# A decoder layer on eight cores: softmax row sums on TensorE alone, weights of the first projections in halves, and new orders

## What was changed

- `ADDED` goes; with `CHAINS` empty, units 0 to 2 sum each of their four key tiles with a matmul group against ones, and GpSimd has no `add` jobs.
- The four loads of 512 KB with a group's query and key weights (`QK`) become eight of 256 KB (`WQ`, `WK`), each with a semaphore and a split of its own. All load numbers shift: 0 to 3 are `WQ`, 4 to 7 `WK`, then `V`, `V`, `KV2` and so on.
- The lists of all five engines are in new orders, with other banks. There are 29 `warm` matmuls in both; 6 stood between the last product of the cross-attention and the first `up` before, 12 do after.
- A tiled unit (3, 7) takes its bank at its first AV in place of its first R.

```diff
-ADDED = (0, 1, 2)
+CHAINS = {}
...
-LOADS = ([("QK", 0), ("QK", 1), ("V", 0), ("V", 1), ("QK", 2), ("QK", 3), ("KV2", 0), ("O", 0), ("O", 1),
-          ("Q2", 0), ("Q2", 1), ("F", 0), ("F", 1), ("O2", 0), ("O2", 1)] + [("F", i) for i in range(2, CHUNKS)])
+LOADS = ([("WQ", g) for g in range(GROUPS)] + [("WK", g) for g in range(GROUPS)]
+         + [("V", 0), ("V", 1), ("KV2", 0), ("O", 0), ("O", 1), ("Q2", 0), ("Q2", 1), ("F", 0), ("F", 1), ("O2", 0), ("O2", 1)]
+         + [("F", i) for i in range(2, CHUNKS)])
 LOAD = {name: n for n, name in enumerate(LOADS)}
+HALVES = 2 * GROUPS
 PLACES = 9
 FFN_RING = [4, 5, 8, 6, 7, 0, 1, 2, 3]
-FIRST_PLACE = {"QK": 0, "V": 4, "O": 6, "KV2": 8, "Q2": 0, "O2": 2}
+FIRST_PLACE = {"WQ": 0, "WK": 0, "V": 4, "O": 6, "KV2": 8, "Q2": 0, "O2": 2}
...
-    warm.2@0 warm.16@7 warm.10@0 warm.9@1 warm.7@0 warm.1@1 warm.11@0 warm.4@1 warm.14@0 warm.0@1 warm.3@0 warm.5@7 warm.8@0 warm.12@1 warm.6@0
-    xT.0.1@1 warm.17@0 warm.13@2 warm.15@7 xT.0.0@6 xT.0.3@0 xT.0.2@2 Q.0@7 K.0@1 K.1@0 M.0.0@1234 Q.1@5 Q.2@2 M.0.1@1367 V.2@0 V.0@3 turn.0@0
...
-    Q.5@0 Q.7@2 turn.4@1 S.4.0@4567 S.4.1@0123 M.5.0@7654 M.5.1@0123 Q.6@4 AV.4.0@7 R.4.0 M.6.0@0125 AV.4.1 R.4.1 R.4.2 AV.4.2 R.4.3 AV.4.3
-    turn.5@6 S.5.0@0123 M.6.1@4567 S.5.1@0123 AV.5.0@5 AV.5.1 R.5.0 M.7.0@7632 R.5.1 AV.5.2 R.5.2 AV.5.3 R.5.3 turn.6@4 S.6.0@0123 M.7.1@4675
...
-    Wo.1.1.3 warm.24@0 warm.27@1 warm.26@0 warm.25@7 warm.28@5 xT.2.0@0 warm.23@1 xT.2.1@1 up.0@02 up.1@76 up.2@1 down.0@34 up.3 down.1 up.4
...
+    warm.14@0 warm.5@6 warm.17@4 warm.27@3 warm.24@4 warm.3@7 warm.22@6 warm.23@4 warm.8@4 warm.26@6 warm.2@3 xT.0.0@1 warm.7@5 xT.0.1@3 xT.0.2@6 Q.0@5
+    xT.0.3@2 Q.1@4 K.0@7 Q.2@3 M.0.0@5260 K.1@1 M.0.1@4072 K.2@5 M.1.0@3046 V.1@2 M.1.1@1640 V.2@5 turn.0@2 Q.3@0 S.0.0@1234 V.3@7 S.0.1@1234 turn.1@5
+    V.0@0 S.1.0@2345 AV.0.0@0 AV.0.1 AV.0.2 R.0.0 S.1.1@4567 AV.1.0@1 R.0.1 AV.0.3 R.0.3 R.1.0 M.2.0@3647 AV.1.1 R.0.2 R.1.1 R.1.2 AV.1.2 AV.1.3 R.1.3
...
+    AV.4.0@7 R.4.0 AV.4.1 AV.4.2 M.6.0@1264 R.4.2 R.4.1 AV.4.3 R.4.3 S.5.0@0123 warm.19@4 M.6.1@6754 S.5.1@0123 AV.5.0@6 AV.5.1 R.5.1 M.7.0@3402 R.5.2
+    R.5.3 AV.5.2 R.5.0 AV.5.3 turn.6@4 S.6.0@0123 M.7.1@4567 S.6.1@0123 AV.6.0@7 AV.6.1 R.6.3 turn.7@6 S.7.0@0123 AV.6.2 R.6.2 R.6.1 R.6.0 AV.6.3
...
+    xT.2.1@3 warm.21@2 warm.12@6 warm.15@5 up.0@51 up.1@36 up.2@7 up.3 down.0@20 up.4 down.1 up.5 up.6 down.2 up.7 up.8 down.3 down.4 down.5 up.9 down.6
+    up.10 down.7 down.8 up.11 up.12 down.9 up.13 down.10 down.11 up.14 up.15 down.12 down.13 down.14 down.15
...
-    norm.3 high.xT.0.1 norm.2 high.xT.0.0 high.xT.0.3 high.xT.0.2 high.Q.0 high.K.0 loadH.3 loadH.2 ctxH loadH.9 high.K.1 high.Q.2 high.Q.1
...
+    loadH.0 norm.2 high.xT.0.0 high.xT.0.1 high.xT.0.2 loadH.1 norm.3 loadH.4 high.xT.0.3 high.Q.0 high.Q.1 loadH.2 high.K.0 high.Q.2 loadH.9 high.K.1
...
-    root.1 root.3 root.0 root.2 loadL.2 bo.0 loadL.6 add.0.1 loadL.10 add.0.2 add.1.1 add.1.2 loadL.13 loadL.7 add.2.1 outL.0 add.2.2 outL.1
-    bo.1 loadL.11 loadL.8 outL.2 root.4 root.5 loadL.14 loadL.12 loadL.16 loadL.18 outL.5 outL.4 loadL.15 outL.6 root.6 root.7 loadL.23 loadL.27
-    loadL.28 b2.1 b2.0
+    root.2 root.0 root.1 loadL.0 root.3 loadL.6 loadL.10 loadL.8 loadL.7 loadL.17 bo.1 loadL.11 bo.0 loadL.12 outL.0 loadL.13 outL.1 outL.2 root.5 root.4
+    loadL.14 loadL.16 loadL.22 outL.5 outL.4 loadL.19 outL.6 loadL.15 root.6 root.7 b2.1 b2.0 loadL.25 loadL.23 loadL.27 loadL.31
...
-    x.1 x.0 x.3 x.2 dma.0 masks dma.1 bias.0 ctx dma.3 dma.4 dma.2 dma.9 dma.6 dma.7 dma.10 dma.8 bias.1 dma.5 dma.12 dma.11 dma.13 dma.16
...
+    x.2 x.0 x.1 dma.0 x.3 dma.1 dma.6 dma.4 dma.5 dma.2 dma.10 dma.8 dma.9 ctx dma.3 bias.2 dma.7 masks bias.0 dma.12 dma.13 dma.17 dma.11 dma.14 bias.1
...
-                older = load_before(LOADS[n])
+                older = [other for other in load_before(LOADS[n]) if landing_of(other) == landing_of(LOADS[n]) or width_of(LOADS[n]) == WIDE]
                 if older and older[-1][0] == "F":
                     sp.wait_ge(h_used, older[-1][1] + 1)
                 elif older:
-                    sp.wait_ge(g_full, max(FULL[item] for item in users_of(older[-1])))
-                sp.dma_start(raw(LOADS[n]), weights[n]).then_inc(w_loaded[place_of(LOADS[n])], DMA)
+                    sp.wait_ge(g_full, max(FULL[item] for other in older for item in users_of(other)))
+                source = halves[n] if n < HALVES else weights[n - HALVES]
+                sp.dma_start(raw(LOADS[n]), source).then_inc(w_loaded[landing_of(LOADS[n])], DMA)
...
-            def add_probabilities(u, k):
-                pool.wait_ge(s_done, max(EXPS["exp", u, j] for j in ((0, 1) if k == 1 else (k,))))
-                if k == 1:
-                    if u - 1 in ADDED:
-                        wait_weighed(pool, ("R", u - 1))
-                    pool.tensor_tensor(P_sum[:, :, :], PT[:, slot(u, 0), :, :], PT[:, slot(u, 1), :, :],
-                                       ALU.add).then_inc(p_added, 1)
-                else:
-                    pool.wait_ge(p_added, ADDS["add", u, 1])
-                    pool.tensor_tensor(P_sum[:, :, :], P_sum[:, :, :], PT[:, slot(u, k), :, :],
-                                       ALU.add).then_inc(p_added, 1)
...
             def sum_rows(u, k):
                 wait_probabilities(u, k)
                 q0 = first_query(u, k)
-                four_heads(BANK["O", u][0], SHARE + q0, SHARE - q0, lambda h: ones[:, :],
-                           lambda h: PT[:, slot(u, k), h, q0:SHARE], False, k == KT - 1).then_inc(weighed, 1)
-
-            def sum_added(u):
-                bank = BANK["O", u][0]
-                wait_probabilities(u, KT - 1)
-                four_heads(bank, SHARE, SHARE, lambda h: ones[:, :], lambda h: PT[:, slot(u, KT - 1), h, :], False, False)
-                pe.wait_ge(p_added, ADDS["add", u, 2])
-                four_heads(bank, SHARE, SHARE, lambda h: ones[:, :], lambda h: P_sum[:, h, :], False, True).then_inc(weighed, 1)
+                end = SHARE if k not in CHAINS.get(u, ()) else first_query(u, CHAINS[u][1])
+                four_heads(BANK["O", u][0], SHARE + q0, end - q0, lambda h: ones[:, :],
+                           lambda h: PT[:, slot(u, k), h, q0:end], False, closes(("R", u, k))).then_inc(weighed, 1)
...
```

More of the change, by code:

```diff
@@ L74, in place_of, with start_of, width_of, landing_of @@
     return FIRST_PLACE[kind] + i
+def start_of(name):
+    return DIM if name[0] == "WK" else 0
+def width_of(name):
+    return DIM if name[0] in ("WQ", "WK") else WIDE
+def landing_of(name):
+    return PLACES + name[1] if name[0] == "WK" else place_of(name)
 def words(text):
@@ new lines @@
+    M.2.1@5762 K.3@3 K.4@2 warm.0@4 turn.2@0 S.2.0@4567 M.3.0@3120 v2.2@3 M.3.1@7065 S.2.1@1234 AV.2.0@6 AV.2.1 K.6@7 turn.3@5 S.3.0@1234 AV.2.2 R.2.1
+    R.2.0 AV.2.3 S.3.1@2345 AV.3.0.0@0 R.2.3 R.3.1.0 AV.3.1.0 AV.3.0.1@1 AV.3.1.1 R.2.2 R.3.2.1 R.3.2.0 AV.3.2.0 R.3.0.0 R.3.3.0 AV.3.2.1 R.3.1.1 R.3.3.1
+    AV.3.3.1 AV.3.3.0 R.3.0.1 Wo.0.1.0@7 Wo.0.1.1 Wo.0.1.2 Wo.0.0.0@5 Wo.0.1.3 Wo.0.0.1 Wo.0.0.2 Wo.0.0.3 K.5@1 v2.3@3 K.7@6 v2.0@7 xT.1.1@5 xT.1.0@2
+    v2.1@3 Q.4@1 warm.28@7 warm.1@7 M.4.0@7530 M.4.1@1426 Q.5@0 Q.7@5 M.5.0@3476 warm.4@0 turn.4@2 M.5.1@3012 S.4.0@4567 Q.6@1 turn.5@0 S.4.1@3456
@@ new lines @@
+    AV.4.0@7 R.4.0 AV.4.1 AV.4.2 M.6.0@1264 R.4.2 R.4.1 AV.4.3 R.4.3 S.5.0@0123 warm.19@4 M.6.1@6754 S.5.1@0123 AV.5.0@6 AV.5.1 R.5.1 M.7.0@3402 R.5.2
+    R.5.3 AV.5.2 R.5.0 AV.5.3 turn.6@4 S.6.0@0123 M.7.1@4567 S.6.1@0123 AV.6.0@7 AV.6.1 R.6.3 turn.7@6 S.7.0@0123 AV.6.2 R.6.2 R.6.1 R.6.0 AV.6.3
+    AV.7.0.1@4 AV.7.0.0@5 S.7.1@0123 R.7.0.0 AV.7.1.1 R.7.1.1 R.7.1.0 AV.7.1.0 R.7.2.1 R.7.0.1 R.7.3.1 AV.7.2.1 AV.7.3.1 Wo.1.1.0@3 Wo.1.0.0@6 Wo.1.0.1
+    Wo.1.1.1 Wo.1.0.2 Wo.1.0.3 sum.1.1 Wo.1.1.2 Wo.1.1.3 warm.11@5 warm.20@1 warm.13@0 warm.9@6 warm.10@0 warm.16@5 warm.6@1 warm.25@7 warm.18@1 xT.2.0@0
@@ L106 @@
[L106 to L109, removed]
@@ L110 @@
-    high.xT.2.1 gelu.0 gelu.1 gelu.2 gelu.3 gelu.4 loadH.24 gelu.5 gelu.6 gelu.7 gelu.8 gelu.9 loadH.26 loadH.25 loadH.27 gelu.10 loadH.28
-    gelu.11 gelu.12 gelu.13 gelu.14 gelu.15
+    loadH.0 norm.2 high.xT.0.0 high.xT.0.1 high.xT.0.2 loadH.1 norm.3 loadH.4 high.xT.0.3 high.Q.0 high.Q.1 loadH.2 high.K.0 high.Q.2 loadH.9 high.K.1
+    loadH.8 ctxH high.K.2 spread.0 high.Q.3 loadH.17 exp.0.1 exp.0.0 loadH.13 exp.0.3 exp.0.2 spread.1 exp.1.0 exp.1.1 exp.1.2 exp.1.3 high.K.3 high.K.4
+    spread.2 exp.2.1 outH.0 exp.2.0 take.v2.2 exp.2.2 exp.2.3 spread.3 exp.3.1 exp.3.0 high.K.6 exp.3.2 exp.3.3 outH.1 outH.2 outH.3.1 outH.3.0 take.v2.3
@@ new lines @@
+    high.K.5 high.K.7 high.xT.1.1 high.xT.1.0 take.v2.0 take.v2.1 high.Q.4 high.Q.5 high.Q.7 spread.4 exp.4.1 exp.4.0 spread.5 high.Q.6 exp.4.3 exp.4.2
+    exp.5.0 exp.5.1 exp.5.3 exp.5.2 spread.6 outH.4 exp.6.0 exp.6.1 exp.6.3 exp.6.2 outH.5 spread.7 exp.7.0 exp.7.1 exp.7.3 exp.7.2 loadH.20 outH.7.0
```

(125 more changed lines are left out.)

27 lines of the change are left out of this document (9 added, 18 removed).

## The computation

```python
x = x + attn(layernorm(x))        # 16 heads of 32, 512 keys: (softmax(q k' / sqrt(32)) v) wo' + bo
x = x + xattn(layernorm(x), ctx)  # causal, q = x Wq', k, v = ctx Wkv', 128 latent columns, 512 keys
x = x + ffn(layernorm(x))         # gelu(x proj1' + b1) proj2' + b2, 512 -> 2048 -> 512
# x: (4, 512, 512) float32, ctx: (4, 1601, 128) of which the first 512 rows are keys
```

## Where the time went without the edit

| what | value |
|---|---|
| time, median of 3 runs | 191.42 us |
| span of the profiled execution, slowest core (core 0) | 188.2 us (cores: 183.0 to 188.2) |
| TensorE busy | 174.1 us (93%) |
| VectorE, ScalarE, GpSimd busy | 121.4, 76.6, 67.8 us |
| core 0, 0 to 12 us: TensorE busy, DMA share | 8.73 us, 0.80 |
| core 0, 12 to 24 us: TensorE busy | 11.98 us |
| core 0, 24 to 27 us: TensorE busy | 1.24 us |
| core 0, 27 to 30 us: TensorE busy | 2.94 us |
| core 0, 99 to 104 us: granted clock | 0.66 |
| core 0, 139 to 144 us: granted clock | 0.74 |
| core 1, both stretches: granted clock | 1.00 |

### Its profile

One profiled execution on the slowest core, in us unless ns is written; L12 is line 12 of the kernel. 1 busy time (PEld: TensorE's weight loads), 2 busy tenths in 40 slices (PEclk: granted clock), 3 DMA queues, 4 the chain that ended last, 5 costly groups with the idle time before them and its releaser, 6 DMA issues.

```text
span 188.2 us, 4557 instructions; the slowest of 8 cores (183.0 to 188.2 us)
## 1 busy us (share of the span) xinstructions
PE 174.1 (93%) x1924; PEld 138.2 (73%) x1924; DVE 121.4 (65%) x265; ACT 76.6 (41%) x122; POOL 67.8 (36%) x50
## 2 busy tenths in 40 slices
PE   4999969999999899999998988999889999999993
PEld 4887837776577567876785756677779998998981
DVE  1699559678938665277675778537656773766333
ACT  5074250850472955436243573743152113281100
POOL 3320505592196579711045220841200000549300
PEclk9999999999999999999996999999969999999999
DMA  6898995000810000027060300000530546410003
GB/s 135 269 304 282 245 308 164 5 0 0 275 63 3 0 5 3 0 14 318 6 203 24 115 5 0 3 3 3 160 118 0 166 180 213 157 71 2 0 0 111
DMA packets 6211, 18.51 MB, mean 98 GB/s; under 512 B 816, under 2 KB 1200, under 8 KB 6192
## 3 DMA queue, kind: packets, MB, share of 16 engines
q1 hardware_dynamic: 5904, 18.09, 30.6%
q10 hardware_dynamic: 288, 0.14, 0.3%
HBM read 17.71 MB, written 0.52 MB: 97 GB/s over the span
## 4 chain that ended last, share of the span: by engine, by line
PE 79%; DMA 7%; DVE 5%; ACT 3%; issue 3%; POOL 1%; SPq 0%; DVEq 0%; ACTq 0%
PE PS L776 12%; PE PS L629 9%; PE PS L652 8%; PE PS L630 8%; PE PS L631 8%; PE PS L653 8%; PE PS L656 7%; PE PS L760 7%; PE PS L728 5%; DMA W_raw<-weights 4%; DMA x_in<-x 3%; PE PS L769 2%; ACT PT L574 2%; PE PS L645 2%; DVE stats L896 1%
## 5 line engine op out<-in xcount | busy, mean ns | idle before, releaser
L424 POOL TENSOR_TENSOR W<-W_raw,W 128x1024 fp32r<-128x1024 f32 x15 | 36.8, 2465 | 63.2 <-DVE W L918 43.6
L652 PE MATMUL PS<-xTH,W 128*128 128x256 f32 (+1 forms) x112 | 32.8, 317 | 0.9 <-ACT xTH L545 0.8
L574 ACT ACTIVATE PT<-PS 128x1024 f32<-128x1024 f32 (+3 forms) x32 | 25.9, 864 | 15.6 <-PE PS L769 15.6
L653 PE MATMUL PS<-xTH,W 128*128 128x256 f32 (+1 forms) x112 | 32.0, 310 | 0.0
L652 PEld LDWEIGHTS PS<-xTH,W 128*128 128x128 f32 x112 | 22.6, 202 | 5.0 <-issue 2.1
L954 DVE TENSOR_REDUCE m_cols<-PS 128x1 f32<-128x512 f32 x32 | 20.2, 684 | 7.0 <-PE PS L728 6.9
L653 PEld LDWEIGHTS PS<-xTH,W 128*128 128x128 f32 x112 | 22.7, 203 | 1.1
L531 ACT ACTIVATE W<-W_raw 128x1024 fp32r<-128x1024 f32 x18 | 18.3, 1054 | 8.3 <-DMA W_raw<-weights 8.3
L959 DVE CUSTOM_DVE_ANT_0 PS<-PS,mask_qk 128x256 f32<-128x256 f32 (+1 forms) x32 | 16.9, 588 | 5.8 <-PE PS L728 5.8
L656 PE MATMUL PS<-xTL,W 128*128 128x256 f32 (+1 forms) x112 | 20.2, 304 | 0.0
L424 DVE TENSOR_TENSOR W<-W_raw,W 128x1024 fp32r<-128x1024 f32 x14 | 18.6, 1334 | 1.6 <-ACT W L531 1.5
(11 more groups left out here) (105 smaller groups left out, 301.3 us busy)
## 6 DMA issues: line engine op xcount, KB each, us to landing
W_raw<-weights SPq DMA_DIRECT2D x29, 512.0 KB, 5.6
x_in<-x SPq DMA_DIRECT2D x4, 256.0 KB, 4.4
biases<-rows SPq DMA_DIRECT2D x3, 256.0 KB, 6.9
mask_qk<-masks SPq DMA_DIRECT2D x1, 256.0 KB, 7.1
C_raw<-ctxT SPq DMA_DIRECT2D x1, 256.0 KB, 8.9
out<-x_in SPq DMA_DIRECT2D x1, 256.0 KB, 2.1
mask_kq<-masks SPq DMA_DIRECT2D x1, 128.0 KB, 6.6
out<-x_in ACTq DMA_DIRECT2D x1, 128.0 KB, 2.1
```

The source lines that it names most:

```text
L424: engine.tensor_tensor(low(name, 0, WIDE), raw(name), high(name, 0, WIDE).bitcast(F32), ALU.subtract).then_inc(wL_ready[LOW_ENGINE[n]], 1)
L574: nc.scalar.activation(PT[:, slot(u, k), :, q0:SHARE], PS[:, b:b + HPG, half + q0:half + SHARE], ACT.Exp, scale=SCALE).then_inc(s_done, 1)
L652: nc.tensor.matmul(dst, high(w, at, P), xTH[:, k, own], start=k == 0, stop=False)
L653: nc.tensor.matmul(dst, low(w, at, P), xTH[:, k, own], start=False, stop=False)
```

## Expected

TensorE, busy for 93% of the slowest core's span, was taken as the bound. Added work of 2.6 us less 1.8, 0.5 and 0.7 gave -0.4 us; with 0.6 us gained from the clock, 190.4 us, range 187.8 to 192.8.

## Timing with the edit

Run time went up by 4.0%.

The changed kernel takes 198.96 us (median of 4 runs, 197.97 to 199.95) against 191.34 us for the kernel before (4 runs, 191.04 to 191.55): a ratio of 1.040, 95% interval 1.0345 to 1.0456. On another chip the same two kernels gave 198.19 and 190.15 us, a ratio of 1.0475 (1.0368 to 1.0581).

The account below looks back on a forecast made before the run.

Parts of the forecast that it names:

- the added ones matmuls cost 2.6 us: Self-attention units 0 to 2: six more groups of ones matmuls, 0.43 us each, add 2.6 us on TensorE's path.
- ScalarE's wait for a weight load and TensorE's 1.76 us of idle go: Ahead of 26.50 us: the load behind ScalarE's 3.88 us wait comes 3 us earlier, so TensorE's idle goes, 1.8 us less.
- the first query projection starts 0.5 us earlier: At 11.38 us: only half of the eight transposes need stand ahead of the first query projection, 0.5 us less.
- 0.7 us go ahead of the maximum product of unit 5: Cross-attention, 99.68 us: both maximum products of unit 5 come ahead of the exponentials TensorE waited for, 0.7 us less.
- the sum, 2.6 - 1.8 - 0.5 - 0.7 = -0.4 us: Whole kernel: added ones matmuls less the load-wait idle, the earlier query projection and the unit 5 wait, -0.4 us.
- the strongest way to a slower kernel: Cores without the load wait gain nothing, new orders open gaps, clock falls stay or grow: about 193.2 us; slower 0.35.
- twelve dummy matmuls gain 0.6 us of clock: Around the last transposes, twelve dummy matmuls instead of six win back a sixth of 3.4 us lost to clock, 0.6 us.

## Looking back

### Why the prediction was wrong

The prediction was 190.4 us, slightly faster than before; the changed kernel took 198.96 us, 7.6 us slower. The main cause of the slowdown is that the new orders put GpSimd's low splits of weights beside VectorE jobs that TensorE waits for. Each such job lasts 1.9 to 2.2 us longer (a split 3.06 instead of 1.2 us, a normalization 2.56 instead of 0.54 us, a split 3.39 instead of 1.2 us), and TensorE stands for 1.0 to 2.0 us, 2.3 us and 1.3 us. Moving four jobs (the low splits of four weight loads, three on GpSimd and one on VectorE), with nothing else changed, took 6.6 us off: from 198.19 to 191.61 us on one chip, where the kernel before took 190.15 us. On a core whose clock was not lowered in either kernel (0.999 and 1.000) it was 6.0 us, and its three waits shrank by 2.0, 2.0 and 1.3 us. In the last of the three the new order also put the split itself, 1.2 us, between two jobs of TensorE's path, and the move took both off at once. The four moves were not measured one by one.

- **That the added ones matmuls cost 2.6 us** (six groups of 0.43 us) was right in kind and about right in size. Alone, in the old orders, they made the kernel 2.7 to 4.8 us slower, so 2.6 us is just under what was measured; over the cores whose clock was at 0.999 or more, the median went from 184.0 to 186.75 us. With the halved loads as well it was 1.022 times the time of before, no more than can be told apart from that.
- **That ScalarE's wait for a weight load and TensorE's 1.76 us of idle go** came true on the core from which it was read. But the prediction took it off whole for the time of the slowest core, and core 1 had no such idle before: its copies waited at most 0.73 us. Close by a new wait of 1.0 to 2.0 us stood, for row maxima held up behind the split of 3.06 us.
- **That the first query projection starts 0.5 us earlier** held on some cores (core 0: 10.53 against 12.59 us) and not on the slowest core of the changed kernel (core 4: 12.65 against 12.52 us).
- **That 0.7 us go ahead of the maximum product of unit 5** was mostly undone: the wait of 0.69 us for exponentials is gone, and one of 0.52 us for row maxima stands there, which VectorE had not yet taken out of a bank that the second maximum product of unit 5 needs.
- **The step that failed is the sum, 2.6 - 1.8 - 0.5 - 0.7 = -0.4 us.** It held only terms read off TensorE's and ScalarE's timelines and put the new orders of VectorE and GpSimd at nothing, without a reason; the runs showed about 5 us of new waits there (1.0 to 2.0, 2.3 and 1.3 us). The sentence on the strongest way to a slower kernel named "other gaps" but priced it at 193.2 us, with none of them worked out. The lists could have been read for it, but only together. GpSimd's has a weight split right behind the roots of the second layer norm in both kernels; the old one had to wait for the high half of its load (10.02 us of idle on core 1) and so missed VectorE's normalization, while the new order takes that high half long before, and the split starts at once. And the new list of VectorE has a weight split between two jobs of the cross-attention's last output, where the old one had none.
- **That twelve dummy matmuls gain 0.6 us of clock** was right in one part and wrong in sign as a whole in the first traces. The fall at the feed-forward's start did go. But the mean clock of the slowest core went from 0.982 to 0.962, 0.038 of 196.8 us lost instead of 0.018 of 188.2, or 7.5 us instead of 3.4. A new fall came behind the wait of 2.29 us, and long stretches at 0.81 came on that chip. They are not needed for the slowdown: on another chip the changed kernel had none of them and was 4.75% slower. How the first chip's 7.6 us divide between them and the waits stays open.

What the moved jobs do not give back, 191.61 against 190.15 us, is a ratio of 1.014 (1.0049 to 1.0236); the ones matmuls alone made 1.020 (1.0146 to 1.0256) on another chip. So the added matmuls can account for what is left, and whether the rest of the new orders wins or loses anything can't be told.

### What to carry to other kernels

Idle time of VectorE and GpSimd is not free to use at the same moment: before moving a long GpSimd job, look which VectorE instruction with SBUF inputs runs beside it, and whether TensorE waits for that one. An instruction whose time jumps in one place (0.54 to 2.56 us, same shape) is the sign; its partner is found in the other engine's timeline at the same start. When such a job is moved, check the new neighbours too. Here, two GpSimd splits put ahead of the layer norm instead of beside it brought the normalization back from 2.56 to 0.55 us, but two VectorE jobs just ahead of it went from 0.29 us to 0.67 and 1.82 us. A split that stands in an engine's list does no harm as long as it waits for its load, so look for when it becomes ready, in the list of the engine that releases it.
